# Expert weights spread by DMA and multiplied in before the second product, in the feed-forward parts of a four-layer kernel

### What is the reference?

```python
# layer 0: 8 experts; n = layernorm(x)
score = n @ W_gate + b_gate                    # [token, 8]
w = where(score is in its row's top 2, score, 0)
y = sum_e w[:, e] * (relu(n @ W1[e] + b1[e]) @ W2[e] + b2[e])
x = x + tanh(g_ffn[0]) * y

# layer 1: 2 shared experts (64 wide) and 16 routed ones (32 wide); n = layernorm(x)
probs = softmax(n @ router_w)
comb = top 2 of probs, others 0, divided by (their sum + 1e-9)
out = sum_n (silu(n @ wg_s) * (n @ wu_s)) @ wd_s
out = out + sum_e (silu(n @ wg_r[e]) * (n @ wu_r[e]) * comb[:, e]) @ wd_r[e]
x = x + tanh(g_ffn[1]) * out

# layer 3: a butterfly is a fixed linear map of 9 stages (512 wide)
h = gelu(butterfly(n @ W_exp + b_exp, up) + up_bias)
y = butterfly(h, down) @ W_con + b_con
x = x + tanh(g_ffn[3]) * (y + down_bias)
```

### What was edited?

- Layer 0: the routing weights, turned to [expert, token], are stored to DRAM (`kept`), and loaded back spread over all 128 partitions (`spread`, 512 KB for each pair of experts). VectorE multiplies `hidden` with them before the second product. TensorE adds the eight experts and the bias product in one PSUM bank; VectorE adds that to x once a turn. The bias and weight operands are padded to 128 rows.
- Layer 1: the same through DRAM (1 MB for each turn) instead of the one-hot matmul; GpSimd multiplies them in and normalises the rows of turns 1 and later. The routing runs up to two turns ahead in both layers.
- The gate's bias, and layer 3's output bias, are added by VectorE and GpSimd instead of by matmuls of one row.
- Both butterflies are folded during layer 0's part (162 operations), with the stage weights loaded stage by stage by the same queue that loads `spread`. The loops of layers 0 and 1 are unrolled.

```diff
@@ layer0_ffn
             def _(sp):
-                sp.dma_start(up_w[:, :, :, :, :], bc(A["up_w"], [P, 9, 2, 2, 256])).then_inc(up_loaded, 16)
-                sp.wait_ge(up_loaded, 16)
+                load_fold(0)
+                load_fold(1)
+                load_down(0)
+                load_down(1)
+                for t in range(T):
+                    s = t % 2
+                    sp.wait_ge(weightT_ready, t + 1)
+                    sp.dma_start(kept[t, :, :], weightT[0:E, s, :]).then_inc(weight_kept, 16)
+                    sp.wait_ge(weight_kept, 16 * (t + 1))
+                    for e in range(0, E, 2):
+                        need(sp, weighed, E * (t - 2) + e + 2)
+                        sp.dma_start(spread[:, s, e:e + 2, :], bc(kept[t:t + 1, e:e + 2, :], [P, 2, G4 * P])).then_inc(spread_loaded[s], 16)
+                    if t + 2 < BUTTERFLY_STAGES:
+                        load_fold(t + 2)
+                for i in range(2, BUTTERFLY_STAGES):
+                    load_down(i)
 
             def _(pool):
                 pool_rstd(nc, K, pool, ln_chain, rstd_ready)
-                butterfly(nc, pool, K.w["up_rows"], fold_rows, up_w, fold, False)
+                butterfly(nc, pool, K.w["up_rows"], fold_rows, up_w, up_loaded, fold, False)
+                butterfly(nc, pool, K.w["down_rows"], fold_rows, down_w, down_loaded, fold_down, True)
 
             def _(pe):
-                    nc.tensor.matmul(K.J[:, 0, 0:G4 * E], K.ones_row[0:1, :], bc(K.w["b_gate"][0:1, :].unsqueeze(1), [1, G4, E]),
-                                     start=True, stop=False, skip_group_check=True)
+                def second(t, e):
+                    n = E * t + e
+                    pe.wait_ge(weighed, n + 1)
+                    for j in range(G4):
+                        m = nc.tensor.matmul(K.O[:, t % 2, j * P:(j + 1) * P], hidden[:, n % 3, j * P:(j + 1) * P],
+                                             K.w["w2_0"][:, e, :], start=False, stop=(e == E - 1 and j == G4 - 1), skip_group_check=True)
+                    m.then_inc(y_ready, 1)
+                for t in range(T):
+                    for e in range(E):
+                        second(t, e)
+                        if e + 2 < E:
+                            first(t, e + 2)
+                        elif t + 1 < T:
+                            first(t + 1, e + 2 - E)
...
             def _(v):
-                        for j in range(G4):
-                            nc.vector.scalar_tensor_tensor(out=to, in0=K.O[:, e % 2, j * P:(j + 1) * P],
-                                                           scalar=weight[:, s, j, e:e + 1], in1=acc[:, j, :],
-                                                           op0=ALU.mult, op1=ALU.add).then_inc(y_added, 1)
+                def weigh(t, e):
+                    n = E * t + e
+                    if e == 0:
+                        v.wait_ge(spread_loaded[t % 2], 16 * (E // 2) * (t // 2 + 1))
+                    v.wait_ge(relu_ready, n + 1)
+                    nc.vector.tensor_tensor(hidden[:, n % 3, :], hidden[:, n % 3, :], spread[:, t % 2, e, :], ALU.mult).then_inc(weighed, 1)
+                def finish(t):
+                    v.wait_ge(y_ready, E * (t + 1))
+                    xs = K.x[:, G4 * t:G4 * t + G4, :]
+                    nc.vector.tensor_tensor(xs, K.O[:, t % 2, :].rearrange("p (j d) -> p j d", j=G4), xs, ALU.add).then_inc(x_done, 1)
...
+                    weigh(t, 5)
+                    if t + 3 < T:
+                        normalise(t + 3)
+                    weigh(t, 6)
+                    context_statistics(t)
+                    weigh(t, 7)
+                    if t > 0:
+                        statistics(t - 1)
+                nc.vector.tensor_tensor(K.hot[:, :, :], bc(K.w["ident"][:, :].unsqueeze(1), [P, NB, P]),
+                                        bc(K.plug[:, :].unsqueeze(2), [P, NB, P]), ALU.mult)
+                finish(T - 1)
+                statistics(T - 1)
@@ butterfly: the stage is the outer loop now, the row the inner one
+def load_stage(sp, source, w, stage_loaded, fold, rows_count, transposed, i):
+    stage = BUTTERFLY_STAGES - 1 - i if transposed else i
+    need(sp, fold, butterfly_ops(rows_count, i - 1))
+    sp.dma_start(w[:, i % 2, :, :, :], bc(source[:, stage, :, :, :], [P, 2, 2, 256])).then_inc(stage_loaded[i % 2], 16)
@@ layer1_ffn
             def _(sp):
-                sp.dma_start(down_w[:, :, :, :, :], bc(A["down_w"], [P, 9, 2, 2, 256])).then_inc(down_loaded, 16)
+                for t in range(T):
+                    s = t % 2
+                    sp.wait_ge(combT_ready, t + 1)
+                    sp.dma_start(kept[t, :, :], combT[:, s, :]).then_inc(comb_kept, 16)
+                    sp.wait_ge(comb_kept, 16 * (t + 1))
+                    need(sp, weighed, ROUTED * (t - 1))
+                    rows_of = kept[t, :, :].rearrange("(c i) q -> i c q", i=4)
+                    for i in range(4):
+                        sp.dma_start(spread[32 * i:32 * i + 32, s, :, :], bc(rows_of[i:i + 1, :, :], [32, ROUTED, G4 * P]))\
+                            .then_inc(spread_loaded[s], 16)
 
             def _(pool):
-                butterfly(nc, pool, K.w["down_rows"], fold_rows, down_w, fold, True)
+                def weigh(t, ch):
+                    n = CH * t + ch
+                    if ch == 1:
+                        pool.wait_ge(spread_loaded[t % 2], 64 * (t // 2 + 1))
+                    pool.wait_ge(product_ready, n + 1)
+                    nc.gpsimd.tensor_tensor(hidden[:, n % 4, :], hidden[:, n % 4, :], spread[:, t % 2, ch - 1, :], ALU.mult)\
+                        .then_inc(weighed, 1)
+                for t in range(T):
+                    for ch in range(1, CH):
+                        weigh(t, ch)
+                    if t + 3 < T:
+                        normalise(t + 3)
 
             def _(pe):
-                        m = nc.tensor.matmul(K.T[:, bank, :], K.w["spread"][0:E, ch - 1, :], combT[0:E, s, :], start=True, stop=True)
...
+                for n in range(N):
+                    t, ch = divmod(n, CH)
+                    if n + 2 < N:
+                        up(n + 2)
...
+                    down(n)
 
             def _(v):
-                        nc.vector.tensor_tensor(hidden[:, s, :], gated[:, s, :], K.T[:, s, :], ALU.mult).then_inc(hidden_ready, 1)
@@ layer3_ffn
             def _(pool):
                 pool_rstd(nc, K, pool, ln_chain, rstd_ready)
+                pool.wait_ge(prepared, 3)
+                for t in range(TURNS4):
+                    pool.wait_ge(xn_ready, done(t + 1))
+                    own = K.x[:, G4 * t:G4 * t + G4, :]
+                    nc.gpsimd.tensor_tensor(own, own, bc(y_bias[:, :].unsqueeze(1), [P, G4, D]), ALU.add).then_inc(x_biased, 1)
 
             def _(pe):
-                        if ch == CH - 1:
-                            for j in range(G4):
-                                m = nc.tensor.matmul(K.J[:, s, j * P:(j + 1) * P], K.ones_row[0:1, :], y_bias[0:1, :],
-                                                     start=False, stop=True, skip_group_check=True)
```

More of the change, by code:

```diff
@@ L900, in _, with first @@
[L900 to L906, removed]
+                        m = nc.tensor.matmul(K.O[:, t % 2, j * P:(j + 1) * P], weightT[:, t % 2, j * P:(j + 1) * P], b2[:, :],
+                                             start=(j == 0), stop=False, skip_group_check=True)
+                    m.then_inc(bias_added, 1)
+                def first(t, e):
+                    n = E * t + e
+                    need(pe, relu_ready, n - 1)
+                    nc.tensor.matmul(K.S[:, n % 2, :], K.w["w1_0"][:, e, :], xnT[:, t % 3, :], start=True, stop=True).then_inc(h_ready, 1)
@@ new lines, in _ @@
+                rows(0)
+                gate(0)
+                rows(1)
+                gate(1)
+                first(0, 0)
+                first(0, 1)
+                turn_weights(0)
+                rows(2)
+                turn_weights(1)
+                biases(0)
+                for t in range(T):
+                    for e in range(E):
+                        second(t, e)
+                        if e + 2 < E:
+                            first(t, e + 2)
+                        elif t + 1 < T:
+                            first(t + 1, e + 2 - E)
+                        if e == 0 and t + 2 < T:
+                            gate(t + 2)
+                        if e == 4 and t + 2 < T:
+                            turn_weights(t + 2)
+                        if e == 6 and t + 3 < T:
+                            rows(t + 3)
+                        if e == 7 and t + 1 < T:
+                            biases(t + 1)
@@ L923, in relu @@
[L923 to L938, removed]
@@ L942, in _ @@
                 copy_weights(0)
-                run_turns(act, turn)
+                copy_rows(2)
+                copy_weights(1)
+                for t in range(T):
```

(268 more changed lines are left out.)

422 lines of the change are left out of this document (185 added, 237 removed).

### What does the profiler show before the change?

How to read it: one execution, slowest core, us unless ns; L and a number is a source line. 1 busy time by engine, 2 the same in 40 slices (tenths; PEclk the granted TensorE clock), 3 DMA queues, 4 the chain that set the end, 5 groups by cost and what they waited for, 6 DMA issues and landing times. The chain is left out here.

```text
span 1742.8 us, 31421 instructions
## 1 busy us (share of the span) xinstructions
PE 1528.9 (88%) x11815; PEld 1109.9 (64%) x11817; DVE 1155.3 (66%) x2502; ACT 667.4 (38%) x965; POOL 559.3 (32%) x606
## 2 busy tenths in 40 slices
PE   3999978897979998999999999999287869989889
PEld 2777645665634455888888888887174635555556
DVE  5999867886567774666666666666638457777732
ACT  1555422331111212444444444444102316666634
POOL 2343369303063002333333232333108133344210
PEclk9999989995579999999999999999657669999989
DMA  5242020000020000000000000000000000000001
GB/s 173 75 150 68 20 109 1 0 1 1 0 109 1 0 1 16 7 10 8 10 8 10 9 9 11 8 7 1 9 0 1 1 9 10 11 11 12 3 16 33
DMA packets 46474, 40.75 MB, mean 23 GB/s; under 512 B 6799, under 2 KB 44156, under 8 KB 45836
## 3 DMA queue, kind: packets, MB, share of 16 engines
q1 hardware_dynamic: 45080, 38.48, 6.9%
q10 hardware_dynamic: 1268, 0.53, 0.1%
HBM read 36.78 MB, written 2.10 MB: 22 GB/s over the span
## 5 line engine op out<-in xcount | busy, mean ns | idle before, releaser
L1805 POOL TENSOR_TENSOR l_exp<-l_exp,l_rec 128x1024 f32<-128x1024 f32 x64 | 121.3, 1896 | 371.4 <-DVE l_rec L1679 371.4
L1663 DVE TENSOR_REDUCE l_top<-S 128x8 f32<-128x1024 f32 x64 | 78.3, 1224 | 113.8 <-PE S L1578 113.8
L1538 PE MATMUL J<-l_ctxT,w_wkv 128*128 128x128 f32 x1024 | 124.4, 280 | 5.0 <-DMA l_ctxT<-in_ctxT 5.0
L1538 PEld LDWEIGHTS J<-l_ctxT,w_wkv 128*128 128x128 f32 x1024 | 118.3, 194 | 8.9 <-issue 5.1
L1551 PE MATMUL J<-w_wkv,l_ctxT 128*128 128x512 f32 x256 | 121.1, 596 | 0.0
L1677 DVE TENSOR_REDUCE l_rec<-l_exp 128x8 f32<-128x1032 f32 x64 | 78.6, 1227 | 52.6 <-ACT l_exp L1749 52.6
L2351 PE MATMUL T<-w_ident,l_exp 128*128 128x128 f32 x512 | 70.9, 283 | 23.6 <-ACT l_exp L2447 23.6
L2351 PEld LDWEIGHTS T<-w_ident,l_exp 128*128 128x128 f32 x512 | 58.6, 145 | 47.3 <-ACT l_exp L2447 47.3
L2452 ACT COPY l_expT<-T 128x1024 f32<-128x1024 f32 x64 | 64.8, 1012 | 61.1 <-PE T L2351 61.1
L926 ACT ACTIVATE f_hidden<-S,w_b 128x512 f32<-128x512 f32 x64 | 44.0, 687 | 105.5 <-PE S L875 105.5
L883 PEld LDWEIGHTS O<-w_w,f_hidden 128*128 128x128 f32 x512 | 65.5, 193 | 28.0 <-issue 19.7
(11 more groups left out here) (414 smaller groups left out, 3736.0 us busy)
## 6 DMA issues: line engine op xcount, KB each, us to landing
l_ctxT<-in_ctxT SPq DMA_DIRECT2D x64, 128.0 KB, 2.1
f_up_w<-in_up_w SPq DMA_DIRECT2D x1, 4608.0 KB, 13.7
f_down_w<-in_down_w SPq DMA_DIRECT2D x1, 4608.0 KB, 13.7
ctx<-in_ctx SPq DMA_DIRECT2D x8, 512.0 KB, 5.0
x<-in_x SPq DMA_DIRECT2D x4, 512.0 KB, 7.1
l_mask_bc<-in_mask_BxS_fk SPq DMA_DIRECT2D x4, 512.0 KB, 6.0
w_wkv<-in_L_xattn_Wkv SPq DMA_DIRECT2D x1, 2048.0 KB, 9.4
l_kT<-in_ctxT SPq DMA_DIRECT2D x32, 64.0 KB, 1.8
```

The source lines that it names most:

```text
L1538: m = nc.tensor.matmul(K.J[:, i, t * P:(t + 1) * P], K.w["wkv2"][:, j, f:f + P], ctxT[:, b % 4, j, :], start=(j == 0), stop=(j == 1))
L1663: nc.vector.tensor_reduce(top[:, s, :], grid, AX.X, ALU.max).then_inc(max_ready, 1)
L1805: nc.gpsimd.tensor_tensor(exp[:, s, :, 0:P], exp[:, s, :, 0:P], bc(rec[:, s, :].unsqueeze(2), [P, NT, P]), ALU.mult)\
```

### How long did it take before?

| | us |
|---|---|
| median of 3 runs | 1739.36 |
| lowest, highest | 1737.25, 1750.83 |
| the profiled execution | 1744.81 |
| its span | 1742.8 |
| PE busy | 1528.9 (88%) |
| DVE busy | 1155.3 (66%) |
| POOL busy | 559.3 (32%) |

### What was predicted before the run?

A different engine was to end each part: GpSimd's folding in layer 0, PE in layers 1 and 3. Savings of 5 + 22 + 9 = 36 us gave 1703 us, between 1675 and 1724 in 8 cases of 10.

### What happened to the run time?

The kernel now needs 0.65% more time.

The changed kernel took 1755.29 us (1752.53 to 1758.56, 14 runs), the kernel before 1744.62 us in the runs beside it: a ratio of 1.0065, 95% interval 1.0044 to 1.0085. It is a little slower.

What follows compares the result with a forecast made beforehand.

Steps and rivals of the forecast that it cites:

- 42 operations left: Layer 0, second butterfly's last seven stages: loaded only during turn 6, folding over 30 us, about as long as PE's last two turns.
- -5 was forecast: Layer 0's feed-forward part: expected to end only some 5 us earlier than in the kernel before.
- The prediction's own pace: Layer 0, GpSimd's folding: 21.37 us for 31 operations, used to time the last 42 operations at over 30 us.
- a turn of 16 us and a part 22 us shorter: Layer 1's feed-forward: PE needs about 15 us, VectorE nearly as much, so 16 a turn; 22 us saved after 13 taken back.
- the step that charged the trip through DRAM once: Layer 1: two routings and the DRAM round trip counted as a later start, within the 13 us taken back.
- The 13 us taken back for start and stalls: Layer 1: later start and stalls around VectorE's routing take 13 us back from some 35 us saved over eight turns.
- Eight one-row groups of 1.08 us: Layer 3's final chain, PE without gaps: removing these groups saves 9 us; GpSimd's addition hides.
- 7 us were forecast for store and spread load: Layer 0's start: the first second product, at 236 us before, comes about 7 us later, waiting for store and spread load.
- the two kinds of stretches: Layer 0 before the change: TensorE busy 18.5 of 23 us with GpSimd folding, 22.5 without.
- The turn of layer 0: Layer 0: 18 to 19 us a turn, PE's work about 16.7, with VectorE's multiplication meeting the folding in every turn.
- the strongest way to a slower time: Layer 0: multiplications and folding delay each other, GpSimd ends 50 us late, about 1750 us; slower overall given 0.03.

### Why was the prediction wrong?

It forecast 1703 us (1675 to 1724), 36 us faster than the kernel before. The change came out 0.65% slower (ratio 1.0065, 1.0044 to 1.0085). **The main cause is that two kinds of DMA loads came too late for their readers.** With the butterflies' stage loads moved earlier in layer 0's queue and nothing else, the changed kernel took 1735.06 us instead of 1755.29; with layer 1's routing, and so its spread loads, earlier and nothing else, it took 1715.2 us. Either edit alone turns the result from slower to faster than the kernel before (ratios 0.9953 and 0.9837). Against the forecast, layer 0 missed by 26.6 us, layer 1 by 18.4 and layer 3 by 4.1.

- **The largest miss, layer 0: the folding was starved by its place in a shared DMA queue.** The prediction took GpSimd to have 42 operations left when the queue reached the second butterfly's last seven stages, and to end about when TensorE's last two turns do. It saw that these seven stages queue behind the spread loads, but overlooked that the first butterfly's seven later stages do as well, one a turn. GpSimd waited 44.6 us for them, so that all 54 operations of the second butterfly were left at 368.2 us. It ended at 420.3 us, 16 us after VectorE, and the part took 198.7 us instead of 177.1: +21.6 us where -5 was forecast. With only the stage loads moved earlier in that queue, the second butterfly began at 330.4 us, the part took 177.2 us and the kernel 1735.06 us. The fault was to time the loads by the folding's need instead of by the issuing queue's program order. By the Trainium skill, "DMA: Bandwidth & Descriptors", section "Anatomy of one DMA — SWDGE (gpsimd) path", a semaphore wait happens on the issuing sequencer before dispatch. The trace agrees for this queue, which is SyncE's: the stage load went out at 348.5 us, right behind the spread loads that waited for the weights. (The prediction's own pace, 31 operations in 21.37 us, gives 29 us for 42 operations, where it wrote over 30.)
- **Layer 1: the routing was too late for the trip through DRAM.** The forecast was a turn of 16 us and a part 22 us shorter. The changed kernel has a turn's weights copied 5.5 us before TensorE stands still for them (558.8 against 564.3 us), but store and spread load take 8.7 us. PE waited 34.7 us in eight such waits, in six of them 4.5 us or more. After one of these its next groups ran at up to twice their time (2.08 us against 1.05), with a granted clock of 0.52. Turns took 22 us, and the part 184.8 us: 3.6 us saved. With only the routing moved some 10 us earlier the part took 145.7 us, turns 16.3 us, and the kernel 1715.2 us. So the price of a turn's work was right (16 forecast). What failed is the step that charged the trip through DRAM once, as part of a later start: it was paid in every turn. The 13 us taken back for start and stalls were too much once that is mended, as the part can save 42.7 us and not 22; and eight turns of 16 us instead of 21 are 40 us, where the prediction wrote 35.
- **Layer 3: the gap behind the removed matmuls was not read.** Eight one-row groups of 1.08 us were to give 9 us; they gave 4.9. ScalarE reloads the table of its activation function (1.28 us) in each pass of its loop. Before, the one-row group covered that; afterwards PE waited. With ScalarE's loop unrolled the part fell from 79.0 to 74.0 us, 9.9 us below the kernel before. The trace of the kernel before had shown the table load beside the one-row group. The Trainium skill, "ScalarE: Activation LUTs", section "What ACT_TABLE_LOAD costs", gives about 1283 ns for the load, and the 1.28 us here agree.
- **The start of layer 0 was mis-sized.** 7 us were forecast for store and spread load; the first second product came 14.9 us later (251.0 against 236.1). About 6 us are the second turn's routing put ahead of the first's weights (their transposition at 239.2 against 233.3 us). The other 9 us are what store and spread load put between that transposition and the product (11.8 us against 2.8), 2 us over the forecast. This was read from the traces and not tried alone.
- **Why layer 0 gains nothing even with the folding in time.** In the kernel before, only the turns beside the folding were slow: they took 22 to 24 us until the folding ended at 320 us, and 18 to 19 us after it, about as long as the changed kernel's. The prediction had the two kinds of stretches before it (TensorE busy 18.5 of 23 us with the folding, 22.5 without), but did not say how many turns of each there are. So the start's 15 us use up what the first turns gain.
- **What was right, in part.** The turn of layer 0 (18 to 19 us forecast, 18.4 on average in the middle six), and the place of the strongest way to a slower time: layer 0's GpSimd ending late, which it priced at 50 us; the part ended 21.6 us later. Its mechanism was wrong. It had multiplications and folding delay each other, but with the folding hardly pausing a multiplication took 877 ns on average instead of 846, and TensorE's last product started no later (170.3 and 174.8 us after the part's start in two executions, against 175.0 in the changed kernel). By the Trainium skill, "GPSIMD Engine Reference", section "1. Specifications", GpSimd shares its SBUF interfaces with VectorE, with contention for instructions with two SBUF inputs. The traces agree that it exists (with the stage loads earlier, a multiplication took 0.67 to 0.69 us once the folding had ended and 1.20 us just before); it was not the cause.

With both kinds of loads earlier and ScalarE's loop unrolled the kernel took 1694.65 us (0.9724 of the kernel before). That this is near the forecast of 1703 is partly luck: layer 1 then gives twice what was forecast for it (43.6 us less than before), layer 3 what was forecast (9.9 us), and layer 0 nothing (181.7 us against 177.1).

### What carries over to other kernels?

When work moves from a compute engine to a DMA, write out the issuing queue's program order with the wait of every entry, and give each load two times: when the queue can reach it, and when its reader needs it. A load that comes too late costs its delay in each turn, and the TensorE that idles behind it can lose clock as well. Before counting a removed instruction as time, look at what ran beside it on the other engines.

### What did the runs show of the hardware?

- A stall of 4.5 us inside a stream of matmuls cost more than itself. PE had run at a granted clock of 1.00; after the stall three groups took 2.08, 1.91 and 1.66 us where the same groups take 1.05, 1.02 and 1.02, which is the lower of the two levels (1.2 against 2.4 GHz) for most of 5 us: the granted clock was 0.52 from 568.7 to 573.8 us. With the routing earlier, stalls of 1.2 us left the groups behind them at 1.06 us.
- GpSimd's product of two SBUF tiles of 128x512 (float32) took 1.26 us. With layer 1's routing earlier, four of them a turn did not hold up TensorE's turns of 16.3 us.
- ScalarE's loop in layer 3 has a single activation function, and yet each of its eight passes loaded the table (1.28 us each). Unrolled, it loaded the table once.
